# Row sums of a windowed softmax on VectorE, in a merged order of two attentions

## The chip, the cores and the metric

One Trainium2 chip, eight cores, each with the same program on two of the sixteen sequences; nothing passes between cores. The time is device microseconds of the slowest core. Engines: PE (TensorE), DVE (VectorE), ACT (ScalarE), POOL (GpSimd), SP (SyncE, here it only issues DMAs). Everything is float32.

## The reference, cut to what matters

Two layers. In the first, a normalised x goes through two branches, a latent attention of 16 heads ("a") and a local transformer of depth 2 ("f"); the product of one with the silu of the other is added to x. In the second, a Mamba-2 block and a mixture of experts ("c") follow in the same manner. The change lies in the local attention of "f":

```python
# 8 heads of 64, window 64; per window: the keys of the window before and of its own
sim = jnp.einsum('bhwid,bhwjd->bhwij', bq, bk)
sim = jnp.where(mask, -jnp.finfo(sim.dtype).max, sim)
attn = jax.nn.softmax(sim, axis=-1)
out = jnp.einsum('bhwij,bhwjd->bhwid', attn, bv)
```

## The kernel before, in words

A core holds NB = 2 sequences ("batches" b) of 256 tokens. Every engine has a hand-written instruction stream: each piece of work is a step, and each engine has a function of the same name for its part. `run` goes through one list, ORDER, and emits the parts in that order, so all engines queue their work in one sequence and meet through semaphores.

ORDER is first_x, then a merge of five streams, then C_STEPS (the "c" part). The streams are the local transformer of batch 0, that of batch 1, the latent attention (`a_...`), the single step c_weights and 24 warm steps (two matmuls on a weight tile, whose result nobody reads). The string MERGE says whose next step comes, one character a step: `0`, `1`, `a`, `c`, `w`.

```python
    steps = {name: iter(stream) for name, stream in streams.items()}
    order = [next(steps["_" + name]) for name in MERGE]
```

For a layer l and batch b the local transformer's steps are f_proj (four, with a rotary turn for which SP swaps halves by DMA), f_norms, f_v, f_att(l, b, s) for s = 0 to 6, f_wo, f_ln (two parts), f_mlp (two parts), and at the very end f_end and c_ln. The latent attention has a_proj, a_kv, eight a_max (DVE takes row maxima of a whole quad of PSUM banks), two a_maxT (with four DMAs of SP each), ten a_exp and two a_out.

f_att works on pairs of heads: pair s has 4 blocks of 128 rows by 128 keys, 128x512 in all, in the tile MS. Its relay:
- PE writes scores for two pairs at once (f_scores, L493; steps s = 0 and 2).
- DVE masks and scales each block and takes its negative maximum into fnm (L1282, four passes a pair; step s).
- ACT takes the exponential of each block in place (L981) and, with accum_out, its row sums into fsum.
- One step later DVE takes the reciprocal of the four sums into frs (L1292), after the masking of the next pair in its queue.
- POOL multiplies MS by frs (L1653).
- Two steps after the masking PE transposes the four blocks (L510), ACT copies them to PP (L992), and a step later PE multiplies by V (L525 to L529) and DVE copies the output to OT (L1296).

Four PSUM banks are handed round among all other products; a warm step writes into the bank that the next step will take, and so waits until it is free. ACT loads a function table whenever a step needs another set than the last one: natural log and exponential for most, Gelu in f_mlp part 0 and the experts, Silu in f_end.

c_weights: SP has brought the weights of the "c" part; ACT takes an exponential of one small tile, DVE scales three (L1196, L1198), POOL multiplies the convolution weights.

Of the kernel before, what the change touches and what calls it, by code (L numbers as in the profile page):

```python
# [25 lines left out]
ALU = mybir.AluOpType  # L26
ACT = mybir.ActivationFunctionType
AXX = mybir.AxisListType.X
# [39 lines left out]
def layout():  # L68
# [48 lines left out]

F_NAMES = (
    "ln_rstd shifted squared turned rotated "
    "k_rnorm k_final norms q_rnorm f_v f_v2 f_negmax f_exp f_rsum f_probs f_probsT f_oT "  # L120
    "f_affine x1 c_rstd c_xn f_gelu f_hidden f_res f_silu f_gated "
).split()

# [11 lines left out]
for r in range(PLANES):  # L135
# [19 lines left out]

NWARM = 24
MERGE = (
    "ww00waww1100a110a1a11a001www10w0ww1ww10ww0a10aw110a1aww011a01a010a11a01w10a10a101a001aw1001ww10a1a00"
    "aw0010a1010a10a10a01010ac010101w"
)  # L160


# [14 lines left out]
def build(nc, x, w, tables, out):  # L177
    place, spans, width = layout()
    ctx = ExitStack()
    with ctx:  # L180
        def sb(name, shape, dt=F32):
            return ctx.enter_context(nc.sbuf_tensor(name, shape, dt))

        def sem(name):
            return ctx.enter_context(nc.semaphore(name))
# [3 lines left out]
        def wt(name, rows=128):  # L189
            a, n = place[name]  # L190
            return W[0:rows, a:a + n]
# [48 lines left out]
        norms = sb("norms", [128, NB, TOK])  # L240
# [8 lines left out]
        MS = sb("MS", [128, NMS, SW])  # L249
        fnm = sb("fnm", [128, FUNITS, 2])  # L250
        fsum = sb("fsum", [128, FUNITS, 2])
# [55 lines left out]
        S = {name: sem(name) for name in NAMES}  # L307
# [6 lines left out]
        def weights(name):  # L314

            at, _ = place[name]
            return weights_in[next(i for i, (a, e) in enumerate(spans) if a <= at < e)]
# [24 lines left out]
        def bank_filled(name):  # L342
            n = work_place[name]
            return work_filled[n % NBANK], n // NBANK + 1

        def bank_to_read(name):
            n = work_place[name]
            return WORK[n % NBANK], work_read[n % NBANK]
# [23 lines left out]
        def pair(t, b, s):  # L372

            per = t.shape[1] // NB
            n = b * per + 2 * s % per
            return t[:, n:n + 2, :].rearrange("p n k -> p (n k)")

        def pair_rows(t, b, s):
            n = b * FH + 2 * s
            return t[:, n:n + 2, :].rearrange("p n u -> p (n u)")  # L380
# [489 lines left out]
        def _(act):  # L870
            act.wait_ge(consts, EARLY_CONSTS)
            A = act.activation
            loaded = [None]

            def log_exp():

                if loaded[0] != "log_exp":
                    act.sem_inc(spacer, 1)
                    act.preload_act_table_set("natural_log_exp_and_others")  # L879
                    loaded[0] = "log_exp"  # L880
# [94 lines left out]
            def f_exps(l, b, s):  # L975

                log_exp()
                for i in range(4):
                    act.wait_ge(S["f_negmax", b], 4 * (l * FP + s) + i + 1)
                    P = pair(MS, b, s)[:, i * 128:i * 128 + 128]  # L980
                    m = A(P, P, ACT.Exp, scale=-1.0, bias=pair_rows(fnm, b, s)[:, i:i + 1],  # L981
                          accum_out=pair_rows(fsum, b, s)[:, i:i + 1])
                m.then_inc(S["f_exp", b], 1)

            def f_copy_pT(l, b, s):
# [10 lines left out]
            def f_att(l, b, s):  # L996

                if 2 <= s < FP + 2:
                    f_copy_pT(l, b, s - 2)
                if s < FP:  # L1000
                    f_exps(l, b, s)
# [181 lines left out]
        def _(dve):  # L1183
# [79 lines left out]
            def f_att(l, b, s):  # L1263

                if s == 0:
                    dve.wait_ge(weights("band"), 16)
                    dve.wait_ge(S["q_rnorm", b], 2 * (l + 1))
                k = l * FP + s
                if s < FP:

                    if s >= 3:
                        dve.wait_ge(S["f_probsT", b], k - 2)
                    if s % 2 == 0:
                        for i in range(2):
                            dve.wait_ge(*bank_filled(("f_s", l, b, s // 2, i)))
                    dve.sem_inc(spacer, 1)
                    both = [bank_to_read(("f_s", l, b, s // 2, i)) for i in range(2)]
                    for i in range(4):
                        h = 2 * s + i // 2
                        c = slice(i * 128, i * 128 + 128)  # L1280
                        t, a = both[i // 2][0], s % 2 * SW + i % 2 * 128
                        dve.tensor_tensor_reduce(pair(MS, b, s)[:, c], t[:, a:a + 128],  # L1282
                                                 wt("band")[:, i % 2 * 128:i % 2 * 128 + 128],
                                                 qn[:, 2 * b + i % 2, h:h + 1], 3.0e38, ALU.add, ALU.min,
                                                 pair_rows(fnm, b, s)[:, i:i + 1]).then_inc(S["f_negmax", b], 1)
                    if s % 2 == 1:
                        dve.wait_ge(S["f_negmax", b], 4 * k + 4)
                        for _, free in both:
                            dve.sem_inc(free, 1)
                if 1 <= s < FP + 1:  # L1290
                    dve.wait_ge(S["f_exp", b], k)
                    dve.reciprocal(pair_rows(frs, b, s - 1), pair_rows(fsum, b, s - 1)).then_inc(S["f_rsum", b], 1)  # L1292
                if 3 <= s:
                    dve.wait_ge(*bank_filled(("f_o", l, b, s - 3)))
                    t, free = bank_to_read(("f_o", l, b, s - 3))
                    dve.tensor_copy(OT[:, b, s - 3, :], t[:, 0:SEQ]).then_inc(S["f_oT", b], 1)  # L1296
                    dve.wait_ge(S["f_oT", b], k - 2)
                    dve.sem_inc(free, 1)
# [295 lines left out]
            def c_diag(k):  # L1594
# [8 lines left out]
            steps = {  # L1603
                "first_x": first_x, "c_weights": c_weights, "f_proj": f_proj, "f_norms": f_norms,
                "f_att": f_att, "f_wo": f_wo, "f_ln": f_ln, "f_mlp": f_mlp, "f_end": f_end,
                "a_kv": a_kv, "a_max": a_max, "a_exp": a_exp, "c_ln": c_ln, "c_dt": c_dt,
                "c_conv": c_conv, "c_conv_bc": gates, "c_diag": c_diag, "c_rows": c_rows, "c_decay": c_decay, "c_weight": c_weight,
# [281 lines left out]
```

## Time and profile before

| | |
|---|---|
| three runs | 215.0, 234.3 and 239.87 us (median 234.3) |
| profiled execution, its own time | 215.03 us |
| its span, first to last instruction | 213.2 us on the slowest core (210.6 to 213.2 over the eight) |
| instructions | 4135: PE 1392 matmuls, DVE 406, ACT 292, POOL 70 |

The profile is of core 7. Busy time counts instructions, not waits. Times on the timeline are microseconds from the first instruction; the merged part runs from about 8 to 162 us, the "c" part from there to the end.

### The profile page before, as it was taken

What the parts mean: (1) busy time and instruction counts of PE and PEld (TensorE: products, weight loads), DVE (VectorE), ACT (ScalarE), POOL (GpSimd) and SP (SyncE); (2) the same over time, 40 slices, a digit from 0 to 9 for tenths busy, and PEclk for the clock granted to TensorE, in tenths of its full rate; (3) what the DMA queues carried; (4) which work ended last, traced back from release to release, by engine and by line L of the source; (5) the groups of instructions that cost most, each with busy time, mean ns of one, the idle gap of its engine ahead of it and who ended that gap; (6) DMA issues with size and microseconds to landing.
All of it is one profiled execution on the core that took longest, in us unless ns stands there. A gap on an engine that the chain in (4) does not pass through costs nothing.

```text
span 213.2 us, 4135 instructions; the slowest of 8 cores (210.6 to 213.2 us)
## 1 busy us (share of the span) xinstructions
PE 190.7 (89%) x1392; PEld 120.2 (56%) x1392; DVE 144.5 (68%) x406; ACT 126.3 (59%) x292; POOL 60.6 (28%) x70
## 2 busy tenths in 40 slices
PE   6989999977999999999897996999996999998832
PEld 2675555655776757756545653766773544453421
DVE  2694988875757589879745566236566279899972
ACT  3246643798521965665697769641885384832681
POOL 2029240143310000442263103340000004577920
PEclk9999999999999999999999999799998899999995
DMA  5944289930000002023212000000000000000001
GB/s 122 308 180 185 78 188 317 331 82 0 3 3 5 0 0 76 26 103 105 89 58 51 0 3 0 3 2 3 0 2 0 0 0 0 0 5 0 0 2 49
DMA packets 5156, 12.66 MB, mean 59 GB/s; under 512 B 880, under 2 KB 1424, under 8 KB 4880
## 3 DMA queue, kind: packets, MB, share of 16 engines
q1 hardware_dynamic: 5136, 12.41, 18.9%
q8 instruction: 11, 0.18, 0.4%
q14 instruction: 9, 0.07, 0.1%
HBM read 6.87 MB, written 0.26 MB: 33 GB/s over the span
## 4 chain that ended last, share of the span: by engine, by line
PE 65%; DVE 20%; issue 7%; ACT 4%; POOL 2%; DVEq 0%; ACTq 0%; POOLq 0%
PE bank L493 5%; PE quad L394 4%; PE bank L413 4%; PE bank L478 4%; PE bank L672 3%; PE bank L771 3%; PE bank L510 3%; PE quad L635 3%; PE quad L657 3%; DVE MS L1282 3%; PE bank L435 3%; PE bank L580 3%; PE bank L553 3%; PE bank L525 3%; PE bank L436 2%
## 5 line engine op out<-in xcount | busy, mean ns | idle before, releaser
L1627 POOL TENSOR_TENSOR QK<-QK,swapped 128x512 f32<-128x512 f32 x16 | 20.2, 1271 | 57.6 <-DMA swapped<-sines 57.6
L1653 POOL TENSOR_TENSOR MS<-MS,frs 128x512 f32<-128x512 f32 x16 | 16.6, 1039 | 42.6 <-DVE frs L1292 42.6
L981 ACT ACTIVATE MS<-MS,fnm 128x128 f32<-128x128 f32 x64 | 24.8, 388 | 5.1 <-DVE fnm L1282 3.8
L1282 DVE CUSTOM_DVE_ANT_0 MS<-bank,W,qn 128x128 f32<-128x128 f32 x64 | 18.3, 347 | 8.4 <-PE bank L493 8.0
L1378 DVE TENSOR_REDUCE nmax<-quad 128x4 f32<-128x1024 f32 x16 | 18.8, 1220 | 1.6 <-PE quad L635 1.3
L943 ACT ACTIVATE squares<-bank 128x512 f32<-128x512 f32 x16 | 9.6, 597 | 15.9 <-DVE sines L1249 15.7
L1054 ACT ACTIVATE PT<-quad 128x1024 f32<-128x1024 f32 x16 | 15.5, 1018 | 3.1 <-PE quad L657 2.5
L510 PE MATMUL bank<-W,MS 128*128 128x128 f32 x64 | 11.2, 300 | 5.7 <-POOL MS L1653 5.7
L413 PE MATMUL bank<-W 128*128 128x256 f32 x48 | 13.4, 395 | 1.5 <-ACTq L946 0.7
L992 ACT ACTIVATE PP<-bank 128x512 f32<-128x512 f32 x16 | 9.5, 595 | 8.4 <-PE bank L510 8.4
L1248 DVE TENSOR_TENSOR QK<-bank,rope 128x512 f32<-128x512 f32 x16 | 11.0, 687 | 5.0 <-PE bank L436 4.3
L1663 POOL TENSOR_TENSOR QK<-W,dt 128x512 f32<-128x512 f32 x3 | 3.1, 1048 | 37.7 <-ACT dt L1101 37.7
L493 PE MATMUL bank<-QK 64*64 64x128 f32 (+1 forms) x192 | 13.4, 304 | 0.0
L510 PEld LDWEIGHTS bank<-W,MS 128*128 128x128 f32 x64 | 7.3, 147 | 8.7 <-POOL MS L1653 7.2
L981 ACT ACTIVATION_READ_ACCUMULATOR MS<-MS,fnm 128x1 f32 x64 | 11.9, 186 | 0.0
L493 PEld LDWEIGHTS bank<-QK 64*64 64x64 f32 (+1 forms) x192 | 8.1, 149 | 6.0 <-issue 4.0
L1296 DVE COPY squares<-bank 128x256 f32<-128x256 f32 x16 | 6.7, 420 | 6.9 <-PE bank L529 6.6
L580 PE MATMUL bank<-hn,W 128*114 128x256 f32 (+1 forms) x48 | 11.2, 383 | 0.0
L879 ACT ACT_TABLE_LOAD x8 | 10.3, 1283 | 1.4 <-POOL hT L1620 1.1
L1249 DVE TENSOR_TENSOR sines<-bank,rope 128x512 f32<-128x512 f32 x16 | 10.9, 680 | 0.0
L413 PEld LDWEIGHTS bank<-W 128*128 128x128 f32 x48 | 8.2, 189 | 4.5 <-issue 3.8
L886 ACT ACT_TABLE_LOAD x8 | 10.3, 1283 | 0.5 <-ACT K L1121 0.2
(219 smaller groups left out, 428.5 us busy)
## 6 DMA issues: line engine op xcount, KB each, us to landing
swapped<-sines SPq DMA_DIRECT2D x32, 128.0 KB, 2.1
W<-w SPq DMA_DIRECT2D x1, 1562.0 KB, 17.5
W<-w SPq DMA_DIRECT2D x1, 1561.5 KB, 11.8
V<-V SPq DMA_DIRECT2D x8, 128.0 KB, 6.3
W<-w SPq DMA_DIRECT2D x1, 793.5 KB, 6.8
W<-w SPq DMA_DIRECT2D x1, 642.5 KB, 9.8
W<-w SPq DMA_DIRECT2D x1, 544.0 KB, 8.5
W<-w SPq DMA_DIRECT2D x2, 256.0 KB, 6.4
```

Of the source, the lines that this page charges most:

```text
L413: mm(t[:, 0:SEQ], wt("fqk0_0")[:, 0:128], wt("fqk0_0"), start=True, stop=True)
L493: m = mm(t[rows, j * SW:j * SW + SW][:, into], QK[lo:lo + 64, 2 * g + j, 0, tokens(b)][:, q], QK[lo:lo + 64, 2 * g + j, 1, tokens(b)][:, k ...
L510: m = pe.transpose(t[:, i * 128:i * 128 + 128], pair(MS, b, s)[:, i * 128:i * 128 + 128], ident)
L580: m = mm(t[0:HCN[c], half * SEQ:half * SEQ + SEQ], wt(f"w1{l}")[:, a:a + HCN[c]], hn[:, tokens(b)], start=True, stop=True)
L981: m = A(P, P, ACT.Exp, scale=-1.0, bias=pair_rows(fnm, b, s)[:, i:i + 1], accum_out=pair_rows(fsum, b, s)[:, i:i + 1])
L1054: A(PT[:, s % 2, 2 * i:2 * i + 2, :, :].rearrange("p n c q -> p (n c q)"), quad[:, i * 1024:i * 1024 + 1024], ACT.Exp, scale=ADH ** -0.5). ...
L1248: TT(QK[:, p, :, tokens(b)], rows2(t[:, :]), rope[:, l, 0:4:2, :], ALU.mult)
L1249: TT(sines[:, b, k % NSIN, :, :], rows2(t[:, :]), rope[:, l, 1:4:2, :], ALU.mult)\
L1282: dve.tensor_tensor_reduce(pair(MS, b, s)[:, c], t[:, a:a + 128], wt("band")[:, i % 2 * 128:i % 2 * 128 + 128], qn[:, 2 * b + i % 2, h:h + ...
L1378: dve.tensor_reduce(out[:, 2 * i:2 * i + 2, :], quad[:, i * 1024:i * 1024 + 1024].rearrange("p (g t k) -> p g t k", g=2, t=2), AXX, ALU.ma ...
L1627: gp.tensor_tensor(QK[:, p, :, tokens(b)], QK[:, p, :, tokens(b)], swapped[:, b, k % NSIN, :, :], ALU.add)\
L1653: gp.tensor_tensor(P, P, pair_rows(frs, b, s - 1).unsqueeze(2).to_broadcast([128, 4, 128]), ALU.mult)\
```

## The change

ACT's exponentials no longer write row sums. DVE sums the four blocks of a pair in one pass over MS into fsum, waits for its own result through the new semaphore f_sum, and takes the reciprocal as before. The merge string is a new one over the same streams: the same number of characters of each kind, 24 of them warm steps.

```diff
-    "k_rnorm k_final norms q_rnorm f_v f_v2 f_negmax f_exp f_rsum f_probs f_probsT f_oT "
+    "k_rnorm k_final norms q_rnorm f_v f_v2 f_negmax f_exp f_sum f_rsum f_probs f_probsT f_oT "
 MERGE = (
-    "ww00waww1100a110a1a11a001www10w0ww1ww10ww0a10aw110a1aww011a01a010a11a01w10a10a101a001aw1001ww10a1a00"
-    "aw0010a1010a10a10a01010ac010101w"
+    "w0aw1w1001a10waa10a11wa1ww10a1www101a001a0wawwww010a100a1010a0101011w00a11w001a11a1w10a1w011a01a0w0w"
+    "1a0ww010a010a0a10010a0a011001w1c"
 )
@@ ACT, f_exps
-                    m = A(P, P, ACT.Exp, scale=-1.0, bias=pair_rows(fnm, b, s)[:, i:i + 1],
-                          accum_out=pair_rows(fsum, b, s)[:, i:i + 1])
+                    m = A(P, P, ACT.Exp, scale=-1.0, bias=pair_rows(fnm, b, s)[:, i:i + 1])
@@ DVE, f_att
                 if 1 <= s < FP + 1:
                     dve.wait_ge(S["f_exp", b], k)
+                    dve.tensor_reduce(pair_rows(fsum, b, s - 1), pair(MS, b, s - 1).rearrange("p (r k) -> p r k", r=4),
+                                      AXX, ALU.add).then_inc(S["f_sum", b], 1)
+                    dve.wait_ge(S["f_sum", b], k)
                     dve.reciprocal(pair_rows(frs, b, s - 1), pair_rows(fsum, b, s - 1)).then_inc(S["f_rsum", b], 1)
```

In the new order batch 1's local attention of each layer runs ahead of batch 0's: of layer 0, f_att(0,1,0) to f_att(0,1,4) come before f_att(0,0,0), with a_max(3) just ahead of f_att(0,1,2) and three warm steps behind it, a_max(4) just ahead of f_att(0,0,2), and a warm step, a_exp(0) and three warm steps between f_att(0,0,2) and f_att(0,0,3). Of layer 1, the order is f_att(1,1,0), a warm step, f_att(1,1,1), f_norms(1,0,0), a_maxT(1), f_att(1,1,2), a warm step, f_v(1,0), f_att(1,1,3), f_att(1,1,4); and f_att(1,0,2), two warm steps, f_att(1,0,3), f_wo(1,1), f_att(1,0,4). The two f_mlp pairs of layer 0 are neighbours, no longer parted by a_exp(1). At the end come f_wo(1,0), a_exp(9), f_ln(1,1,1), f_ln(1,0,0), f_ln(1,0,1), f_mlp(1,1,0), f_mlp(1,0,0), a_out(0), f_mlp(1,0,1), a_out(1), f_end(0), f_mlp(1,1,1), f_end(1), c_ln(0,0), c_ln(0,1), c_ln(1,0), a warm step, c_ln(1,1), c_weights.

## Rows read from the trace of the kernel before

**Rows 1.** The page, part 1: busy us, share of span, instructions.
```profile
PE 190.7 (89%) x1392; PEld 120.2 (56%) x1392; DVE 144.5 (68%) x406; ACT 126.3 (59%) x292; POOL 60.6 (28%) x70
```

**Rows 2.** Busy time by stage: length, PE, PEld, DVE, ACT, POOL, PEclk, DMA, GB/s.
```profile
9.80:36.20 26.40, 25.79 (x156) 15.75 (x154) 21.24 (x32) 13.29 (x25) 10.08 (x8) 1.00 0.61 186
36.20:69.00 32.80, 29.54 (x322) 20.97 (x324) 23.22 (x93) 18.94 (x76) 8.27 (x8) 1.00 0.26 81
69.00:107.00 38.00, 36.60 (x300) 24.67 (x295) 29.90 (x59) 24.90 (x40) 7.58 (x6) 1.00 0.17 57
107.00:152.00 45.00, 40.69 (x427) 26.70 (x426) 22.93 (x104) 30.15 (x93) 13.26 (x12) 0.96 0.05 13
152.00:162.00 10.00, 8.24 (x36) 6.03 (x35) 6.63 (x16) 7.68 (x13) 0.00 (x0) 1.00 0.00 1
```

**Rows 3.** Waits of PE: line waited for, us in total, times, longest.
```profile
PE bank L510 <- POOL MS L1653: 5.7, 4, 2.1
...
PE bank L413 <- ACTq L946: 0.7, 1, 0.7
PE bank L435 <- ACTq L946: 0.6, 1, 0.6
```

**Rows 4.** Timeline, layer 1, batch 0: start, us, engine, line, idle before.
```profile
128.35 1.67 PE L493 MATMUL bank<-QK 64*128 64x128 f32 x24
...
129.95 0.66 PE L510 MATMUL bank<-W,MS 128*128 128x128 f32 x4
130.25 0.35 DVE L1282 CUSTOM_DVE_ANT_0 MS<-bank,W,qn 128x128 f32<-128x128 f32 x1 [1.37 <-PE bank L493]
...
131.34 0.17 DVE L1292 RECIPROCAL frs<-fsum 128x4 f32<-128x4 f32 x1
...
131.60 1.04 POOL L1653 TENSOR_TENSOR MS<-MS,frs 128x512 f32<-128x512 f32 x1 [2.52 <-DVE frs L1292]
...
132.69 0.97 PE L510 MATMUL bank<-W,MS 128*128 128x128 f32 x4 [2.08 <-POOL MS L1653]
```

**Rows 5.** Timeline of PE alone: warm passes, norms, V, transposes, product, softmax.
```profile
40.89 1.56 PE L413 MATMUL bank<-W 128*128 128x256 f32 x6
...
107.22 0.64 PE L446 MATMUL bank<-squares,W 128*32 128x256 f32 x8
...
108.64 1.99 PE L478 MATMUL bank<-W,hT 128*128 128x512 f32 x4
...
119.66 0.60 PE L510 MATMUL bank<-W,MS 128*128 128x128 f32 x4
...
120.79 1.15 PE L657 MATMUL quad<-Q,K 32*128 32x256 f32 x16
121.86 1.07 PE L672 MATMUL bank<-PT,VA 128*32 128x256 f32 x16
```

**Rows 6.** Groups of instructions by shape: busy us, mean ns, idle before.
```profile
L981 ACT ACTIVATE MS<-MS,fnm 128x128 f32<-128x128 f32 x64 | 24.8, 388 | 5.1 <-DVE fnm L1282 3.8
...
L981 ACT ACTIVATION_READ_ACCUMULATOR MS<-MS,fnm 128x1 f32 x64 | 11.9, 186 | 0.0
...
L955 ACT ACTIVATE norms<-norms,cols 64x256 f32<-64x256 f32 x4 | 2.0, 508 | 0.1
...
L1433 DVE TENSOR_REDUCE pool<-cxp 128x2 f32<-128x512 f32 x1 | 0.7, 686 | 0.2 <-DVE dt L1427 0.2
```

**Rows 7.** Busy time by stage, L981 alone: length, ACT busy with both kinds.
```profile
36.20:69.00 32.80, 12.86 (x64) 1.00 0.26 81
```

**Rows 8.** Timeline of DVE: two maxima in line; a wait for itself.
```profile
29.08 2.36 DVE L1378 TENSOR_REDUCE nmax<-quad 128x4 f32<-128x1024 f32 x2 [0.35 <-PE quad L635]
...
33.15 0.69 DVE L1234 TENSOR_TENSOR QK<-QK,bank 128x512 f32<-128x512 f32 x1 [0.22 <-DVE QK L1234]
```

**Rows 9.** The chain that ended last, 69 to 86 us: start, us, what.
```profile
71.66 0.82 ACT L886
```

**Rows 10.** Timeline at the end of the merged part.
```profile
158.75 1.28 ACT L886 ACT_TABLE_LOAD   x1
...
159.97 0.48 DVE L1196 TENSOR_SCALAR W<-W 128x128 f32<-128x128 f32 x2
```

## What the change was predicted to do

> **What bounds the kernel now.** I read the page's busy shares first: PE is busy 89% of the span, DVE 68%, ACT 59% [rows 1]. A share is a mean over stages, so next the busy time by stage. From 9.8 to 162 us, where the two attentions are merged by MERGE, PE works 25.8 + 29.5 + 36.6 + 40.7 + 8.2 = 140.9 of 152.2 us [rows 2]. PE's instructions and their order are fixed by MERGE, and the new string has the same steps in it, 24 warm passes included. So this stretch lasts PE's work, 140.9, plus PE's idle time, 11.3, and a change can win at most that idle time there. Third, what PE waits for: the transposes of the probabilities (L510) for GpSimd's normalised MS, four times, 5.7 us [rows 3]. Fourth, the timeline around one such wait [rows 4]. The reader sees a fixed relay: the second score group leaves PE at 129.95, VectorE masks the next pair in four passes (130.25 to 131.34), only then takes the reciprocal for the pair before (L1292), GpSimd multiplies (131.60, 1.04 us), and PE may go on at 132.69, 2.74 us after the scores. The other three waits have the same shape.
>
> **What is removed: the readouts on ACT.** 64 exponentials give 64 accumulator readouts of 186 ns, 11.9 us by their sum [rows 6]. The sum overstates it: all instructions of L981 together keep ACT busy 12.86 us for 32 exponentials in layer 0 [rows 7], 0.40 us each, where exponential and readout in line would be 0.388 + 0.186 = 0.574. The readout already lies beside the next exponential. The gain on ACT is between 64 x (0.402 - 0.388) = 0.9 us and 11.9 us; it is off the path, and I enter only what it releases (banks, below). The exponential itself stays near 0.39: an activation with the same kind of bias on 256 columns and no readout takes 508 ns [rows 6].
>
> By the Trainium skill (ScalarE: Activation LUTs, "What ACT_TABLE_LOAD costs") an activation with a pointer bias takes 280 + 0.833 N ns, 387 for 128 columns, and neighbours overlap by 93. The row of 388 agrees; an estimate by it is a step of 0.294, or 64 x 0.108 = 6.9 us off ACT. The sum below would be the same by either.
>
> **What is added: 16 sums on DVE.** The trace has no such pass in this place. Nearest rows: one sum of 128x512 from SBUF takes 0.686 us [rows 6], and two of 128x1024 follow one another in 2.36 us, so half of one step is 0.59 [rows 8]. The reciprocal then waits for its own engine's result; such a wait costs 0.22 [rows 8]. One pair thus costs 0.59 to 0.91 us. I take 0.91, since the 0.686 row has exactly this input. That is 14.6 us more on DVE, 7.3 in each layer's attention. The sum stands in the queue ahead of the reciprocal, and behind it the copy of the output (f_o) and the next pair's masking. The exponentials that it needs are long done, as DVE has masked the next pair meanwhile. So at each of the four waits the relay grows from 2.74 to 3.65. Without a new order this would cost 4 x 0.91 = 3.6 us.
>
> **What is moved.** Most steps move by a few places. What matters is how much PE work now lies between scores and transposes. From the rows [rows 4, 5]: scores 1.6 us, three warm passes 1.49, transposes and product of one pair 1.13 (about 0.53 + 0.60), sixteen score matmuls of the latent attention 1.07, a V projection 1.92, norms 1.42. First transposes of a batch (T0) need 0.30 + two maskings 2.4 + 0.91 + 0.26 + 1.04 = 4.8 us after the first scores; T1 needs 3.65 after the second scores, 4.15 in layer 0, where a maximum of 2.36 us [rows 8] is just ahead on DVE (it starts with the scores' 1.6 us on PE and ends 0.76 after them, not 0.30); T2 2.28 after T1.
> - Layer 0, batch 1: T1 is covered by T0 and three warm passes, 2.0; waits 2.1.
> - Layer 0, batch 0: T0 is covered by 0.53 + 0.60 + 1.07 + 1.6 = 3.8; waits 1.0, after which T1 has its cover.
> - Layer 1, batch 1: T0 is covered by a warm pass, norms, two small transposes and scores, 3.8; waits 1.0. T1 has 0.53 + 0.5 + 1.92 + that 1.0; enough. T2 arrives 5.08 after the second scores and needs 5.93; waits 0.85.
> - Layer 1, batch 0: T1 is covered by T0 and two warm passes, 1.5; waits 2.1.
>
> Together 7.05 against 5.7: **+1.35**. With 0.59 for the sum each of the five falls by 0.32, and it is -0.25.
>
> Second, the layer norms: f_ln(0,0,0) now follows f_wo(0,0) with one matmul step between, and f_ln(1,0,1) directly f_ln(1,0,0). The residual, two shifts and the square behind them leave PE about 0.9 and 0.7 us that were filled: **+1.6** (0 if other work runs late).
>
> Third, the Gelu tables: the two f_mlp of layer 0 were parted by a_exp(1); now they are neighbours, and 16 table loads become 13 (two in layer 0, one at the end). A load takes 1.28 us [rows 10], and 0.82 us of one is on the chain at 71.7 [rows 9]. PE idles only 1.4 us in that stage [rows 2], which is all that can be won: **-1.4** (0 if the wait goes to another).
>
> Fourth, warm passes that waited for a bank held by ACT, 0.7 + 0.6 [rows 3]: ACT is lighter now, **-1.3** (0 to -1.3).
>
> Fifth, the end. c_weights goes from ahead of f_end to last. Its three DVE passes stood between the residual and the gate, and its exponential put a log table load ahead of the Silu load that ended at 160.03 [rows 10]. Up to 0.7 on either; but the Wo product now comes ahead of the last w2 on PE. One warm pass (0.5) also leaves the path behind c_ln. **-0.7** (0 to -1.2). GpSimd's part of c_weights stays behind its last f_att, and on SP's queue the swaps of f_proj and the weight loads behind them keep their sequence up to a few places; the row maxima (four DMAs of a_maxT) have over 6 us of PE work until they are used, 1.6 + 1.13 + 1.07 + 2.13 + 0.5 in layer 0.
>
> Sixth, the clock: it shows 0.96 of full from 107 to 152 us [rows 2], so part of that stretch ran at the lower of its levels, 1.2 of 2.4 GHz; 0.04 of 45 us is 1.8. The transposes at 132.69, right after PE had stood still for 2.08 us, took 0.97 [rows 4] where others take 0.60 [rows 5]. A wait of the same length stays there; I take part of it back, **-0.75** (0 to -1.8).
>
> Sum: 1.35 + 1.6 - 1.4 - 1.3 - 0.7 - 0.75 = -1.2 us. The profiled execution took 215.03 us, span 213.2 and 1.8 around it, so **213.8 us**, no change. It stands near the lowest of the three runs, 215.0, not near the median of 234.3: two of the runs took far longer with the same program, and my numbers are for an execution like the profiled one.
>
> **Rivals.** *Faster.* The new order covers the transposes after all: every cover above was counted with nothing late, and a step that runs late elsewhere is free cover. Then the 5.7 us go too, with terms three to six: -5.7 - 4.15 = -9.9, and half of it -5; 205 to 210.7. For it: PE can hold 140.9 us of work without a gap. Against it: the relay got longer, and layer 1, batch 0 has visibly little cover.
>
> *Slower: DVE sets layer 0.* From 36.2 to 69 us DVE works 23.2 of 32.8 us [rows 2]; with eight sums 30.5, and it must also idle where it waits for PE. It idles 9.6 now. If the stage could shed none of that idle time, it would last 40.1, +7.3: 222. It costs over 2% of the time (4.3 us) once DVE's idle time there stays above 32.8 + 4.3 - 30.5 = 6.6. For it: maxima of 2.36 us stand between the pairs in the same queue. Against it: DVE's idle time is mostly slack behind PE.
>
> The Trainium skill (Perfetto Trace Analysis, "Identifying the Most-Contended Engine") judges TensorE by weight-load busy share, not matmul busy; that is 56% here against DVE's 68% [rows 1], so by that rule DVE is the engine to relieve, and the change loads it. The trace bears it out only in part: PE's waits name GpSimd behind DVE, yet PE is idle a mere 3.3 us of that stage.
>
> *Nothing at all:* PE hides both edits; 215, inside my forecast's case.
>
> **How the numbers follow.** No change (210.7 to 219.3) 0.57; faster 0.27; slower 0.16. Two per cent is about what a measurement of this kernel can tell from no change. With the bounds the terms run from -1.2 - 1.6 - 1.6 - 0.5 - 1.05 = -6 to -1.2 + 1.4 + 1.3 + 0.7 + 0.75 = +3, so the likeliest case alone is 209 to 218. The range reaches into both others, 208 to 220, which leaves out about a third of the faster case and half of the slower one, under 2 in 10.
>
> **What would show it.** The readouts of L981 are gone and its busy time per exponential falls below 0.40; 16 sums near 0.69 us, each followed by a gap near 0.2; four or five waits of L510 for GpSimd, 7 us in all, the longest near 2.1 in layer 1, batch 0; 13 table loads; PE idle 9.8 to 162 us again near 11. I am wrong if L510 waits under 3 us, or if DVE fills layer 0 above 95%.

## The result, and the profile after

Slower: 1.0269 times the kernel before (interval 1.0211 to 1.0326). The profiled execution took 221.09 us where 213.8 had been predicted, within 208 to 220. The medians of the two kernels, 227.92 and 224.68 us, hold executions of some 235 us in which cores were slowed whatever the kernel; the ratio leaves those out.

The page of the kernel after: span, busy time of the engines, and the granted clock of PE in 40 slices of 5.5 us.

```profile
span 219.3 us, 4081 instructions; the slowest of 8 cores (214.2 to 219.3 us)
PE 194.6 (89%) x1392; PEld 123.5 (56%) x1392; DVE 154.6 (70%) x422; ACT 116.1 (53%) x225; POOL 60.4 (28%) x70
PEclk9999999975599999999999999979999999999995
```

Against [rows 1] DVE has the 16 added sums, ACT has lost the 64 readouts and three table loads, and PE has the same 1392 matmuls, yet is busy 3.9 us longer. The clock row says why: two slices in layer 0 at half clock. Next the cores, each with its span and mean clock:

```profile
core 1: 218.8 us, clock 0.949
core 2: 214.2 us, clock 0.988
core 3: 219.3 us, clock 0.948
...
core 6: 216.4 us, clock 0.964
core 7: 218.7 us, clock 0.949
```

In one execution of one program the cores lie 5 us apart, roughly in the order of their clocks. So the stretch from 9.8 us to the end of the last w2 product of the merge was read on a slowed core and on one that kept its clock. Columns as in [rows 2]. Kernel before, core 7 (profiled) and core 1 (full clock):

```profile
9.80:159.20 149.40, 139.78 (x1228) 93.84 (x1227) 101.52 (x295) 93.41 (x241) 39.20 (x34) 0.99 0.22 69
9.80:158.10 148.30, 138.43 (x1228) 92.88 (x1227) 101.84 (x296) 93.52 (x241) 39.23 (x34) 1.00 0.22 71
```

Kernel after, core 3 (profiled) and core 2 (full clock):

```profile
9.80:167.50 157.70, 146.86 (x1228) 98.52 (x1226) 113.21 (x314) 84.40 (x174) 39.38 (x34) 0.95 0.20 66
9.80:162.40 152.60, 140.36 (x1233) 94.51 (x1231) 113.86 (x312) 84.36 (x174) 39.44 (x34) 1.00 0.22 69
```

Between the profiled cores the stretch grew by 157.7 - 149.4 = 8.3 us. PE's idle time grew only from 149.4 - 139.8 = 9.6 to 10.8; its busy time, with 1228 matmul records in both, grew by 7.1 us. (0.9 us of this is the Wo product, L709: the new order puts it ahead of the last w2 product, so it now lies inside the stretch.) What follows the stretch shrank from 54.0 to 51.8 us: 8.3 - 2.2 = 6.1, the growth of the span. Two parts can be read off the cores: at full clock the stretch went from 148.3 to 152.6, **+4.3**; the lower clock costs 157.7 - 152.6 = 5.1 after and 149.4 - 148.3 = 1.1 before, **+4.0** net.

Behind the stretch part of this comes back. There the kernel before stood still for 1.73 us (L724), and on its core 7 the six products that follow (L394) took 3.87 us, on core 1 2.74, as on core 3 after. So the whole spans divide otherwise: the cores that kept their clock through the merge went from 210.6 to 214.2, **+3.6**; the slowest core lost 213.2 - 210.6 = 2.6 to the clock before and 219.3 - 214.2 = 5.1 after, **+2.5**.

Where the clock fell: timelines of PE after, first core 2, then core 3, columns as in [rows 4].

```profile
46.63 0.66 PE L510 MATMUL bank<-W,MS 128*128 128x128 f32 x4 [2.10 <-POOL MS L1655]
...
48.19 1.13 PE L468 MATMUL bank<-norms,W 32*128 32x256 f32 x8
49.25 0.66 PE L510 MATMUL bank<-W,MS 128*128 128x128 f32 x4
...
51.27 1.67 PE L493 MATMUL bank<-QK 64*128 64x128 f32 x24 [0.44 <-DVEq L1235]
```

```profile
46.36 1.11 PE L510 MATMUL bank<-W,MS 128*128 128x128 f32 x4 [2.10 <-POOL MS L1655]
...
49.08 2.08 PE L468 MATMUL bank<-norms,W 32*128 32x256 f32 x8
51.08 1.11 PE L510 MATMUL bank<-W,MS 128*128 128x128 f32 x4
...
53.71 2.79 PE L493 MATMUL bank<-QK 64*128 64x128 f32 x24
```

Both cores stand still for 2.10 us at the same wait (layer 0, batch 1, T1). Core 2 goes on at 2.4 GHz; core 3 does the same products at 1.2 until about 59 us. The relay that makes this wait, on core 3:

```profile
44.28 0.69 DVE L1291 TENSOR_REDUCE fsum<-MS 128x4 f32<-128x512 f32 x1
45.01 0.18 DVE L1294 RECIPROCAL frs<-fsum 128x4 f32<-128x4 f32 x1
...
45.26 1.04 POOL L1655 TENSOR_TENSOR MS<-MS,frs 128x512 f32<-128x512 f32 x1 [3.10 <-DVE frs L1294]
```

PE's waits on core 3, as in [rows 3]; some of them on core 2, 9.8 to 164 us; and the added and relieved groups, as in [rows 6]:

```profile
PE bank L510 <- POOL MS L1655: 5.0, 4, 2.1
...
PE bank L563 <- DVE hT L1188: 1.4, 2, 0.8
...
PE bank L478 <- DVEq L1288: 0.8, 1, 0.8
PE bank L493 <- DVEq L1288: 0.6, 1, 0.6
```

```profile
PE bank L510 <- POOL MS L1655: 5.5, 6, 2.1
...
PE bank L493 <- DVEq L1288: 1.0, 2, 0.6
PE bank L478 <- DVEq L1288: 0.8, 1, 0.8
PE quad L657 <- DVE nmax L1380: 0.7, 1, 0.7
PE quad L635 <- DVE K L1365: 0.6, 1, 0.6
```

```profile
L981 ACT ACTIVATE MS<-MS,fnm 128x128 f32<-128x128 f32 x64 | 20.0, 389 | 12.0 <-DVE fnm L1281 11.1
...
L1291 DVE TENSOR_REDUCE fsum<-MS 128x4 f32<-128x512 f32 x16 | 11.0, 685 | 3.8 <-DVE fnm L1281 1.9 <-ACT MS L981 1.7
```

### The profile page after: what moved, and what is told of

The parts are those of the page before. It is cut to its first block, busy times and chain, and to the rows that moved or that the text cites. A ratio compares the mean times of both kernels' runs of the same rounds, so it can differ in the third digit from the quotient of the medians.

```text
span 219.3 us, 4081 instructions; the slowest of 8 cores (214.2 to 219.3 us)
## 1 busy us (share of the span) xinstructions
PE 194.6 (89%) x1392; PEld 123.5 (56%) x1392; DVE 154.6 (70%) x422; ACT 116.1 (53%) x225; POOL 60.4 (28%) x70
## 4 chain that ended last, share of the span: by engine, by line
PE 56%; DVE 23%; issue 8%; ACT 3%; DMA 3%; POOL 3%; SPq 1%; POOLq 1%; DVEq 1%; ACTq 0%
DVE MS L1281 7%; PE bank L580 5%; PE bank L493 4%; PE bank L553 4%; DMA MS<-tables 3%; PE bank L672 3%; PE bank L771 3%; PE quad L635 3%; PE bank L510 3%; PE quad L657 3%; PE bank L588 2%; DVE fsum L1291 2%; PE bank L468 2%; PE bank L478 2%; PE bank L525 2%
## 5 line engine op out<-in xcount | busy, mean ns | idle before, releaser
L981 ACT ACTIVATE MS<-MS,fnm 128x128 f32<-128x128 f32 x64 | 20.0, 389 | 12.0 <-DVE fnm L1281 11.1
L1380 DVE TENSOR_REDUCE nmax<-quad 128x4 f32<-128x1024 f32 x16 | 18.8, 1219 | 2.4 <-PE quad L635 2.0
L510 PE MATMUL bank<-W,MS 128*128 128x128 f32 x64 | 11.7, 311 | 5.0 <-POOL MS L1655 5.0
L493 PE MATMUL bank<-QK 64*64 64x128 f32 (+1 forms) x192 | 14.5, 323 | 0.8 <-DVEq L1288 0.6
L1291 DVE TENSOR_REDUCE fsum<-MS 128x4 f32<-128x512 f32 x16 | 11.0, 685 | 3.8 <-DVE fnm L1281 1.9
L510 PEld LDWEIGHTS bank<-W,MS 128*128 128x128 f32 x64 | 7.8, 155 | 9.2 <-POOL MS L1655 6.7
L493 PEld LDWEIGHTS bank<-QK 64*64 64x64 f32 (+1 forms) x192 | 8.8, 160 | 6.7 <-issue 5.0
L580 PE MATMUL bank<-hn,W 128*114 128x256 f32 (+1 forms) x48 | 11.0, 383 | 0.1
L635 PE MATMUL quad<-K,Q 32*128 32x256 f32 x128 | 9.8, 424 | 0.9 <-DVE K L1365 0.9
L435 PE MATMUL bank<-hT,W 128*128 128x256 f32 x32 | 9.7, 385 | 0.2 <-ACTq L946 0.2
L580 PEld LDWEIGHTS bank<-hn,W 128*114 128x114 f32 (+1 forms) x48 | 8.3, 178 | 2.7 <-DVE hn L1327 0.9
```

The source lines that it names most:

```text
L493: m = mm(t[rows, j * SW:j * SW + SW][:, into], QK[lo:lo + 64, 2 * g + j, 0, tokens(b)][:, q], QK[lo:lo + 64, 2 * g + j, 1, tokens(b)][:, k ...
L510: m = pe.transpose(t[:, i * 128:i * 128 + 128], pair(MS, b, s)[:, i * 128:i * 128 + 128], ident)
L580: m = mm(t[0:HCN[c], half * SEQ:half * SEQ + SEQ], wt(f"w1{l}")[:, a:a + HCN[c]], hn[:, tokens(b)], start=True, stop=True)
L635: m = mm(quad[:, g * 512 + qt * SEQ:g * 512 + qt * SEQ + SEQ], Q4[32 * g:32 * g + 32, a, q0:q0 + 128], K4[32 * g:32 * g + 32, a, bb * SEQ: ...
L1291: dve.tensor_reduce(pair_rows(fsum, b, s - 1), pair(MS, b, s - 1).rearrange("p (r k) -> p r k", r=4), AXX, ALU.add).then_inc(S["f_sum", b], 1)
L1380: dve.tensor_reduce(out[:, 2 * i:2 * i + 2, :], quad[:, i * 1024:i * 1024 + 1024].rearrange("p (g t k) -> p g t k", g=2, t=2), AXX, ALU.ma ...
```

## The experiments

Ratios are against the kernel before, timed beside each.

**One half of the change at a time: e1_sum_old_order, e2_accum_new_order.** e1 is the kernel after with the old MERGE, that is with the diff's sums alone; e2 is the kernel before with the diff's MERGE alone. The edit of e2 (that of e1 takes the same lines the other way, from the kernel after):

```diff
-    "ww00waww1100a110a1a11a001www10w0ww1ww10ww0a10aw110a1aww011a01a010a11a01w10a10a101a001aw1001ww10a1a00"
-    "aw0010a1010a10a10a01010ac010101w"
+    "w0aw1w1001a10waa10a11wa1ww10a1www101a001a0wawwww010a100a1010a0101011w00a11w001a11a1w10a1w011a01a0w0w"
+    "1a0ww010a010a0a10010a0a011001w1c"
```

> The sums on VectorE with the merge string of before. Relay and clock: each of the four waits of L510 for GpSimd grows by 0.9 us (5.7 to about 9.3 us in all), so the two of 1.2 us in layer 0 reach 2.1 us, the length after which the lower clock level followed in layer 1 of before; the granted clock falls in layer 0 as well and the time is 5 to 9 us above before (2.5 to 4%). Relay alone, without the clock: 3.6 us above before (1.7%). Order theory, that the new merge string is what made the changed kernel slow: no more than 1% above before.

> The new merge string with the row sums still accumulated by ScalarE. Relay and clock: the wait ahead of the second transposes of layer 0, batch 1 shrinks from 2.1 to about 1.2 us, the clock stays at its upper level in layer 0, and with the shorter end the time is 0 to 2% below before. Order theory: it is as slow as the changed kernel, 2 to 3% above before, with or without the sums.

e1: 1.0388 (1.0333 to 1.0444). e2: 0.9868 (0.9801 to 0.9935), 213.17 us. The order is a gain of 1.3%, the sums are the loss: 3.9% on the old order, 1.0269 / 0.9868 = 4.1% on the new one. In e2's profiled execution no core falls in layer 0 and all spans lie between 208.7 and 210.0; in its other three, four of 24 cores show mean clocks of 0.965 to 0.98 and 211.9 to 213.4 us. The waits for GpSimd are

```profile
PE bank L510 <- POOL MS L1653: 2.5, 2, 1.3
```

and the stretch on its core 3, all at full clock, lasts 148.2 us:

```profile
9.80:158.00 148.20, 139.47 (x1230) 93.91 (x1229) 101.84 (x297) 90.12 (x238) 39.15 (x34) 1.00 0.22 71
```

The kernel before has 148.3, without the 0.9 us of Wo's product: at full clock the new order alone wins about 1 us in the merged part. It wins more by keeping the clock, and behind the stretch 209.4 - 158.0 = 51.4 us are left against 54.0 (52.5 on core 1).

In e1, core 4 has the whole of the longer relays (four waits, 9.3 us against 5.7):

```profile
PE bank L510 <- POOL MS L1655: 9.3, 4, 2.8
```

**The end alone: e4_before_new_end.** The kernel before with only the last characters of the new MERGE:

```diff
-    "aw0010a1010a10a10a01010ac010101w"
+    "aw0010a1010a10a10a0100a011001w1c"
```

> The kernel before, with only the end of the merge string taken from the changed one: f_mlp(1,0,1), a_out(1), f_end(0), f_mlp(1,1,1), f_end(1), c_ln(0,0), c_ln(0,1), c_ln(1,0), a warm pass, c_ln(1,1), c_weights. If that end is what shortened the way from the last w2 product to the first product of the c part from 9.9 to 7.3 us in the changed kernel, the time is 1.5 to 3 us below before (0.7 to 1.4%). If it only moved a wait, it is within 0.3% of before.

0.9981 (0.9957 to 1.0005): nothing that can be told from no change. Behind the stretch the end brings what was expected: the slowest core (4) has 51.3 us left there against 54.0. But its stretch lasts 152.6 us against 149.4: Wo's product now lies inside it, and its clock there is 0.98 against 0.99 (core 2, at 1.00, takes 149.7). Between cores that kept their clock through the merge the span is 211.0 against 210.6, so the end by itself gains nothing.

**VectorE's load without the relay: e5_scrap_sum_behind.** e2 with 16 sums of the same size, of constant data, right behind the reciprocals:

```diff
@@ DVE, f_att, behind the reciprocal
+                    dve.tensor_reduce(pair_rows(scrap[l], b, s - 1), wt("fv0").rearrange("p (r k) -> p r k", r=4),
+                                      AXX, ALU.add)
```

> The new merge string with ScalarE's accumulation kept, and 16 more sums of 128x512 on VectorE, each right behind the reciprocal and into a scrap tile that nobody reads: VectorE's load of the change without its place in the relay. Relay theory: no wait of L510 grows by the 0.9 us, the first of a pair's sums delays only the next work on VectorE; 0 to 1.5% above the same order without sums, so 1.3% below to 0.3% above before. Load theory: VectorE's queue is what counts wherever the sum stands; as slow as the changed kernel, 2 to 3% above before.

1.0005 (0.9973 to 1.0036), 1.4% above e2. The waits of L510 stay at 2.5 us; on a core at full clock the stretch lasts 150.1 (e2 148.2, after 152.6). So of 4.4 us that the sums cost at full clock, 1.9 come by mere load on DVE and 2.5 by their place ahead of the reciprocal. (The rest of e5's loss is clock: two of its cores fell in layer 0, 214.5 and 215.4 us against 211.1 to 211.6.) DVE is not at its limit with them: in 35.4 to 74 us core 2 of the kernel after has DVE busy 30.91 of 38.6.

**ACT's relief: e10_both_sums.** The kernel after, with the accumulation put back into a tile that nobody reads:

```diff
-                    m = A(P, P, ACT.Exp, scale=-1.0, bias=pair_rows(fnm, b, s)[:, i:i + 1])
+                    m = A(P, P, ACT.Exp, scale=-1.0, bias=pair_rows(fnm, b, s)[:, i:i + 1],
+                          accum_out=pair_rows(fsum_act, b, s)[:, i:i + 1])
```

> The changed kernel with the accumulation put back in ScalarE's exponentials, into a scrap tile that nothing reads; VectorE's sums stay in the relay. ScalarE is then as busy as before (12.9 us of exponentials and readouts per 32), VectorE as in the changed kernel. If ScalarE's relief brings nothing, since ScalarE is not what TensorE waits for: 1.02 to 1.032, as the changed kernel. If the relief was worth the 1.3 us that the prediction gave it at the banks: 0.5 to 1% above the changed kernel, 1.032 to 1.037.

1.025 (1.0186 to 1.0314), as the kernel after. In 35.4 to 74 us the exponentials keep ACT busy 13.05 us again, 10.00 in the kernel after, and it makes no difference: the relief was worth nothing.

**The reciprocal brought forward: e6_after_early, e7_accum_new_early, e8_before_early.** The longest waits are those for the second pair (s = 2). Its reciprocal, in e6 with its sum, now goes ahead of the third pair's masks; the kernels are after, e2 and before.

```diff
@@ e6, DVE, f_att, ahead of the masks (e7, e8: without the sum and its wait)
+                if s == 2:
+                    dve.wait_ge(S["f_exp", b], k)
+                    dve.tensor_reduce(pair_rows(fsum, b, s - 1), pair(MS, b, s - 1).rearrange("p (r k) -> p r k", r=4),
+                                      AXX, ALU.add).then_inc(S["f_sum", b], 1)
+                    dve.wait_ge(S["f_sum", b], k)
+                    dve.reciprocal(pair_rows(frs, b, s - 1), pair_rows(fsum, b, s - 1)).then_inc(S["f_rsum", b], 1)
...
-                if 1 <= s < FP + 1:
+                if 1 <= s < FP + 1 and s != 2:
```

> The changed kernel, with the sum and the reciprocal of pair 1 put ahead of the masking of pair 2 (step s = 2 alone), where VectorE waits for the second scores anyway. Relay theory: the wait of L510 in layer 0, batch 1 falls from 2.1 to about 0.5 us and the one in layer 1, batch 0 from 1.9 to 0; without the long waits the clock holds, and the time falls by 3 to 6 us against the changed kernel, to 1% below to 1.3% above before. Load theory: the same work on the same engine, so no gain.

> The new merge string with ScalarE's accumulation, and the reciprocal of pair 1 ahead of the masking of pair 2. The two waits of L510 (2.5 us in all) fall to under 0.5 us: 1 to 2.5 us below the same order with the late reciprocal, so 1.8 to 2.5% below before. If VectorE's wait for the exponentials takes their place, no gain over that order.

> The kernel before, with only the reciprocal of pair 1 ahead of the masking of pair 2. Relay theory: the four waits of L510 (5.7 us) fall to under 1 us in all, and the low clock behind the wait of 2.1 us in layer 1 goes with them; 4 to 7 us below before (2 to 3%). If VectorE's wait for the exponentials of pair 1 takes their place, within 0.5%.

e6: 1.0104 (1.0049 to 1.0159), L510 waits 2.0 us instead of 5.0, and four of eight cores keep their clock in layer 0 (212.0 to 212.6 us; the others 214.3 to 214.7). e8: 0.9886 (0.9861 to 0.991), about half of the 2 to 3% that the relay theory said. e7: 0.9876 (0.9803 to 0.9948), no better than e2. In e8 and e7 the wait moved: the masks now run later, and with them the release of the banks of the scores (in e7 on core 3 a wait for V's transfer, 1.6 us, besides). In e8:

```profile
PE bank L525 <- DVEq L1292: 4.2, 4, 1.9
```

**The standstill filled: e3_two_warm, e9_seven_warm.** The kernel after with more warm passes ahead of the two long waits: two in layer 0; then four there and three in layer 1.

```diff
@@ e9
-NWARM = 24
+NWARM = 31
...
-    "w0aw1w1001a10waa10a11wa1ww10a1www101a001a0wawwww010a100a1010a0101011w00a11w001a11a1w10a1w011a01a0w0w"
-    "1a0ww010a010a0a10010a0a011001w1c"
+    "w0aw1w1001a10waa10a11wa1ww10a1wwwwwww101a001a0wawwww010a100a1010a0101011w00a11w001a11a1w10a1w011a01a"
+    "0w0w1a0wwwww010a010a0a10010a0a011001w1c"
```

> The changed kernel with two more warm passes (26 in all) ahead of f_att(0,1,3), where PE stands still for 2.1 us in layer 0. Clock theory: PE stands still for 1.1 us there, the granted clock from 46 to 59 us stays at its upper level, and the slowest core gains 3 to 5 us against the changed kernel: within 1.3% of before. Queue theory (VectorE's longer queue sets layer 0, whatever the clock): no gain, 2.7% above before or a little more.

> The changed kernel with seven more warm passes: four ahead of the transposes of layer 0, batch 1 (the wait of 2.1 us, 46.36) and three ahead of those of layer 1, batch 0 (1.9 us, 141.30), 31 in all. Nothing else is touched; the relay and VectorE's load stay. Theory of the clock: without the standstill the granted clock holds 1.00 in 36 to 70 us on all eight cores, spans 213 to 215, the slowest core some 4 to 5 us below the changed kernel: 0.993 to 1.007 of the kernel before, 2 to 3% below the changed kernel. Theory that the relay and VectorE's load alone make the loss: the clock comes back but the time stays at 1.02 to 1.03, since the passes only fill a wait that goes on being waited.

e3: 1.0138 (1.007 to 1.0205); the wait in layer 0 is 1.24 us, and seven cores hold full clock there (213.4 to 215.8 us). Core 2 falls all the same and alone sets the time, 218.1. e9: 1.0051 (1.0021 to 1.0082), 2.1% below the kernel after though PE does seven passes more, and in all 10 timed executions no core's mean clock is under 0.98. The transposes still wait for the same relay, PE is only busy meanwhile:

```profile
PE bank L510 <- POOL MS L1655: 2.5, 6, 0.6
```

From the transposes in layer 0 on, e9's core 4 takes as long as core 2 of the kernel after at full clock, 163.00 - 47.17 = 162.46 - 46.63 = 115.83 us; from the first scores (36.06 and 35.52) to these transposes both take 11.11. The added passes cost no time. Core 2, then core 4 of e9:

```profile
162.46 0.70 PE L724 MATMUL bank<-x1T,W 128*128 128x256 f32 x2
```

```profile
47.17 0.66 PE L510 MATMUL bank<-W,MS 128*128 128x128 f32 x4 [0.38 <-POOL MS L1655]
...
163.00 0.70 PE L724 MATMUL bank<-x1T,W 128*128 128x256 f32 x2
```

Work that nobody reads buys 2.1%. The clock is thus worth 1.0269 - 1.0051, about 4.7 us on the slowest core, near the 5.1 read off cores 2 and 3. It is not the whole price of the sums: 1.0051 / 0.9868 is still 1.9%, some 4 us above e2, near the 4.4 read at full clock.

**One standstill alone: e11_one_delay, e12_delay_elsewhere.** e2, whose profiled execution has no fall in layer 0, with one delay of 0.9 us on DVE in one place:

```diff
@@ e11, DVE, f_att, ahead of the reciprocal (e12: the same for (0, 1, 4))
+                    if (l, b, s) == (0, 1, 2):
+                        dve.tensor_reduce(pair_rows(scrap, b, 0), wt("fv0").rearrange("p (r k) -> p r k", r=4),
+                                          AXX, ALU.add)
+                        dve.tensor_reduce(pair_rows(scrap, b, 1)[:, 0:1], wt("fv0")[:, 0:128], AXX, ALU.add)
```

> The new order with the accumulation kept in ScalarE's exponentials (0.987 of the kernel before, no core below full clock in 36 to 74 us), with one delay in one place: in layer 0, batch 1, ahead of the reciprocal of the second pair, VectorE sums 128x512 and then 128x128 of constant weights into a scrap tile, 0.69 + about 0.25 us. The wait of TensorE there goes from 1.28 to about 2.1 us, as in the changed kernel; nothing else is longer, and VectorE's load is 15 us lower than in the changed kernel. Theory of the clock: the standstill alone is enough, the granted clock falls in 36 to 74 us on most cores, to 0.82 to 0.91, and the slowest core takes 4 to 5 us more, 0.998 to 1.012 of the kernel before. Theory that it takes VectorE's whole load or all the longer relays: 0.9 us at most, 0.987 to 0.992, and the clock stays.

> The same two scrap sums, put in the same layer and batch ahead of the reciprocal of the fourth pair, where TensorE does not wait for GpSimd. All theories expect no loss: 0.985 to 0.992, full clock in 36 to 74 us. If the time rises by 2 us or more here too, it is the passes on VectorE, wherever they are, and not the standstill.

e11: 1.0041 (1.0007 to 1.0076), 1.7% or 3.7 us above e2 for 0.9 us of delay. Its cores:

```profile
core 3: 213.5 us, clock 0.965
core 4: 210.3 us, clock 0.991
core 5: 213.4 us, clock 0.966
core 6: 210.4 us, clock 0.991
```

Six fell, two did not, after the same wait. PE on core 0 (fell) and on core 4:

```profile
46.26 0.65 PE L511 MATMUL bank<-W,MS 128*128 128x128 f32 x4 [2.07 <-POOL MS L1658]
...
47.45 0.69 PE L460 MATMUL bank<-W,norms 128*128 128x128 f32 x2
```

```profile
46.20 0.66 PE L511 MATMUL bank<-W,MS 128*128 128x128 f32 x4 [2.07 <-POOL MS L1658]
...
47.39 0.44 PE L460 MATMUL bank<-W,norms 128*128 128x128 f32 x2
```

The delay costs 0.8 us where the clock holds (210.3 against e2's 209.5) and 3 more where it falls. In all ten timed executions of e11 between three and eight cores have a mean clock under 0.975. e12: 0.9846 (0.9813 to 0.9879), a ratio of the two executions in which no core is under 0.98; there the passes cost nothing, as expected of every theory. In the other two, 217.23 and 215.14 us, four and two cores are at 0.958 to 0.965. The first of these was profiled, and its four cores fell in layer 0. They have e2's wait of 1.28 us, and behind it a second stop of 0.76 to 1.47 us, which the four cores that kept their clock do not have. Here core 4:

```profile
45.78 0.65 PE L511 MATMUL bank<-W,MS 128*128 128x128 f32 x4 [1.28 <-POOL MS L1658]
47.73 0.70 PE L526 MATMUL bank<-PP,V 128*64 128x128 f32 x4 [1.30 <-issue]
...
DMA to landing us min/median/max: 3.3/4.5/5.6
```

The profile names no releaser, but the product needs V, and one of V's two transfers, issued at 42.0, took 5.6 us to land, until 47.6; on core 1, which kept its clock, none took over 3.4. In e5 the same stop on the two cores that fell bears the name DMA V<-V (1.20 and 1.34 us). So a late transfer can make the standstill too; that it made these falls was not tested by itself, and in e7 core 3 waited 0.20 us for GpSimd and 1.59 for V there and kept its clock.

## Why the prediction was wrong

The sum said -1.2 us, the span grew by 6.1. Of the 7.3 us between them, 3.25 lie in the clock (+2.5 for -0.75) and 4.05 in the first five terms, which together said -0.45 where cores that kept their clock through the merge show +3.6. Two steps failed.

The first is the sixth term, the clock, entered at **-0.75**: "A wait of the same length stays there; I take part of it back". It was read only where it had been low, in layer 1 [rows 2]. The first of the waits foreseen, 2.1 us in layer 0, batch 1, came as foreseen (2.10), and no term asked what a standstill of that length does in a stage whose clock had been 1.00 throughout. It took the clock down on seven of eight cores there: +4.0 in the stretch, 1.5 less behind it, **+2.5** in all. That the standstill makes the clock fall is shown from both sides: filled (e9), the clock and 2.1% come back; made alone (e11), the clock falls on six cores.

The second is the gain of the order at full clock. The sums were priced near enough in total: five waits of 0.91, 4.55, where e2's core 3 to core 2 of the kernel after shows 214.2 - 209.4 = 4.8. This is in part luck, as only 3.0 of it are waits of L510 (2.5 to 5.5). Without the sums the first five terms give the order -0.45 - 4.55 = -5.0; from the kernel before's core 1 to e2 it was 209.4 - 210.6 = **-1.2**. The waits of L510 fell as worked out (5.7 to 2.5), but other terms brought little, and waits that stand in no term took their place.

The terms between cores that kept their clock through the merge (core 1 before, core 2 after), and the clock on the slowest:

| term | predicted | measured |
|---|---|---|
| L510 waits for GpSimd | +1.35 | 5.7 to 5.5: -0.2 |
| layer norms | +1.6 | L563 and L568 1.1 to 1.9: +0.8 |
| Gelu tables | -1.4 | 16 loads to 13, as said; no shorter wait of PE found: about 0 |
| banks, warm passes | -1.3 | L946's 1.6 gone, L1288's 1.8 where the same line had 0.4: -0.2 |
| end | -0.7 | 52.5 to 51.8, of which 0.9 is Wo's product, now in the stretch: +0.2 |
| in no term | 0 | waits for L1365, L1380, L1235 and others: +1.7; not found in waits: +1.3 |
| clock | -0.75 | 2.6 to 5.1: +2.5 |

What the 1.3 us are stays open.

- **The relay.** A sum measured 0.685; its own wait was 0.04 (45.01 - 44.28 - 0.69), not 0.22. The two waits of 2.1 came (2.10 and 1.94); the three short ones, 2.85 in all, became four of 1.5 in all on core 2. (The 4.8 us to the first transposes add up to 4.91, which makes two of these 0.1 longer.) By the prediction's own working the five waits without the sum would be 7.05 - 5 x 0.91 = 2.5; e2 has exactly that, 2.5 with a longest of 1.3. And without a new order 5.7 + 3.6 = 9.3 was foreseen, which e1's core 4 shows to the tenth. But e1 lost 3.9%, some 8 us, not 3.6: the waits were right and were not the whole price. Part is the clock (its core 2 has 0.87 in 108 to 160 us, core 3 1.00, spans 221.0 and 217.0); but core 3, which kept its clock to the end of the merge, also takes 5.0 us longer from the first scores to L724 (36.29 to 165.41) than core 1 before (36.54 to 160.71). What made it 5.0 and not 3.6 stays open.
- **In the kernel after** the slower clock itself hid waits: core 2, at full clock, waits 5.5 us at L510 and idles 152.6 - 140.4 = 12.2, core 3 10.8. So the forecast that PE would again idle near 11 us came true for a wrong reason, and neither of its two tests (L510 under 3 us, DVE over 95%) could have caught the loss. A test on the granted clock was missing.
- **The banks.** The longer waits for L1288, DVE's release of the scores' banks, were left out; e2 has them too (1.3 and 0.5). L946's waits are gone in e2, which keeps the readouts, so the order removed them, not ACT's relief; e10 agrees.
- **ACT.** The step of an exponential fell from 0.40 to 10.00 / 32 = 0.31, below 0.40 as said, and ACT's time bought nothing, as the prediction held for ACT's own path.
- **The rivals.** "DVE sets layer 0" forecast the right side and nearly the time, 222, by a price that was not paid: from the first scores of layer 0 to its first MLP product (L580) core 3 of e2 takes 41.2 us and core 2 of the kernel after 43.5, so eight sums cost 2.3 there at full clock, not 7.3; e5 shows that the load by itself, in both layers, is worth 1.9 us. "Faster" was right of the side of the order, -1.3%, not of the change. By the Trainium skill (Perfetto Trace Analysis, "Identifying the Most-Contended Engine") DVE was the engine to relieve; the runs agree in direction (e5 +1.4%, the sums +4.1%), but 4.7 of the sums' 8.7 us were PE's clock and not DVE's time.

The best kernel measured is e2: the new order with the accumulation left in ACT, 0.9868, faster than before and 3.9% below the change. e7 and e8 lie within its interval.

## What to carry to other kernels

Where PE already stands still for a microsecond or more, price a longer wait twice: by its length, and by the work behind it at half the clock. Here 0.9 us of delay at such a place cost 3.7 us, and elsewhere nothing where the clock held. Compare first the cores that kept their clock, so that what the change costs by itself is not read as clock. Where the time is that of the slowest of eight cores, a fall that strikes only some of them costs as much as one that strikes all; so read every core's clock, above all in the stages that were at full clock before, and try filler work ahead of the wait before giving up an edit.

## What was not expected of the hardware

The fall of the clock is not fixed by the wait. In e11 all eight cores waited 2.06 to 2.07 us in the same place and six fell; in the kernel after, seven of eight after 2.10; in e3 one of eight after 1.24; in e6 four of eight, where all eight waited 1.02 us and, behind the transposes, 0.76 more. By the Trainium skill (TensorE: Matmul & The Clock Gate, Part 1) the array's activity is watched in windows that run freely, so that equal programs can change level at different points; the trace agrees so far as cores with equal waits part here. The cores that fall also do so at different points: core 3 of the kernel after began its transposes at 46.36 at half clock, core 0 of e11 did them at full clock and fell about a microsecond later. An exponential's accumulator readout, 186 ns by its row [rows 6], cost ACT (13.05 - 10.00) / 32 = 0.095 us, half of that, and no time of the kernel.
